# Folding the query and key weights into one product in an attention and mixture-of-experts kernel

## The edit

Since q k' = (x Wq + bq)(Wk' x' + bk), the product Wq Wk' is made once, the queries are x (Wq Wk') + Wk bq, and the transposed input takes the place of the keys. What is left of the key bias is the same for all keys of a row and has no effect on a softmax of the row. Each value tile gets a 129th column, minus the scale times the inner product of the row with Wq bk plus bq bk, and each step makes its shift of the exponential by two ScalarE operations instead of one, that add this column and take it off again. The transposed input gets a tile of its own, in the key tile's place, so the up weights are loaded after the last value product of the first stage. Queries and values of all eight chunks are made in the first stage, with one TensorE bank for queries and two for values. The splitting of the up weights starts at step 11 instead of 20.

```diff
+DV = D + 1
-        wq = sb("wq", [P, D]); wk = sb("wk", [P, D])
+        wqT = sb("wqT", [P, D]); wkT = sb("wkT", [P, D]); wqk = sb("wqk", [P, D]); bqk = sb("bqk", [P, 1])
-        xT = wup
-        qT = sb("qT", [P, T]); kT = sb("kT", [P, T]); vp = sb("vp", [P, TILES * D])
+        qT = sb("qT", [P, T]); xT = sb("xT", [P, T]); vp = sb("vp", [P, TILES, DV])
...
+        FOLDED = 7
-        AHEAD_QKV = 5
-        def early_qkv(c):
-            return range(c * AHEAD_QKV * 3 // CHUNKS, (c + 1) * AHEAD_QKV * 3 // CHUNKS)
-        ROUND_STEP = 20
+        ROUND_STEP = 11
...
             def fold():
...
-                mm(PS[:, 6, 2 * D:3 * D], ident[:], reps[:, 2, :], start=False, stop=True).then_inc(S_fold, 1)
+                mm(PS[:, 6, 2 * D:3 * D], ident[:], reps[:, 2, :], start=False, stop=True)
+                pe.wait_ge(S_pq, 32)
+                pe.wait_ge(S_col, 16)
+                mm(PS[:, 6, 3 * D:4 * D], wqT[:], wkT[:], start=True, stop=True)
+                mm(PS[:, 7, 0:1], wkT[:], cols[:, 0:1], start=True, stop=True)
+                mm(PS[:, 7, 1:2], wqT[:], cols[:, 1:2], start=True, stop=True)
+                mm(PS[:, 7, 2:3], reps[:, 3, :], cols[:, 1:2], start=True, stop=True).then_inc(S_fold, 1)
...
+            def queries(c):
+                pe.wait_ge(S_foldc, FOLDED)
+                if c >= 1:
+                    pe.wait_ge(S_qs, c)
+                mm(PS[:, 4, :], wqk[:], xT[:, c * CH:(c + 1) * CH], start=True, stop=True).then_inc(S_q, 1)
+
+            def values(c):
+                if c >= 1:
+                    pe.wait_ge(S_vs, c)
                 for j in range(CT):
-                    last = mm(PS[:, bank, j * D:(j + 1) * D], xT[:, c * CH + j * P:c * CH + (j + 1) * P], wvo[:], start=True, stop=True)
+                    last = mm(PS[:, 5 + j // 2, j % 2 * DV:(j % 2 + 1) * DV], xT[:, c * CH + j * P:c * CH + (j + 1) * P], wvo[:],
+                              start=True, stop=True)
                 last.then_inc(S_v, 1)
...
             for c in range(CHUNKS):
                 if 1 <= c and c + 1 < CHUNKS:
                     messages(c + 1)
-                for n in early_qkv(c):
-                    if n == 2:
-                        pe.wait_ge(S_foldc, 3)
-                    if n >= 2:
-                        qkv_freed(n - 2)
-                    qkv(n, 4 + n % 2)
+                queries(c)
+                values(c)
                 if c >= 2:
                     local(c - 2)
...
                     mm(score(u % 2, w)[:, c0:c0 + n], qT[:, seq * N + i * P:seq * N + i * P + P],
-                       kT[:, seq * N + c0:seq * N + c0 + n], start=True, stop=c0 + n < w)
+                       xT[:, seq * N + c0:seq * N + c0 + n], start=True, stop=c0 + n < w)
...
-                late_qkv(u)
...
             def store_folded():
                 act.wait_ge(S_fold, 1)
-                ac(wvo[:], PS[:, 6, 0:D], ACT.Copy).then_inc(S_foldc, 1)
+                ac(wqk[:], PS[:, 6, 3 * D:4 * D], ACT.Copy).then_inc(S_foldc, 1)
+                ac(bqk[:], PS[:, 7, 0:1], ACT.Copy).then_inc(S_foldc, 1)
+                ac(wvo[:, 0:D], PS[:, 6, 0:D], ACT.Copy).then_inc(S_foldc, 1)
+                ac(wvo[:, D:DV], PS[:, 7, 1:2], ACT.Copy, scale=-SCALE).then_inc(S_foldc, 1)
...
-                ac(bias_bc[:], PS[:, 6, 2 * D:3 * D], ACT.Copy).then_inc(S_foldc, 1)
+                ac(bias_bc[:, 0:D], PS[:, 6, 2 * D:3 * D], ACT.Copy).then_inc(S_foldc, 1)
+                ac(bias_bc[:, D:DV], PS[:, 7, 2:3], ACT.Copy, scale=-SCALE).then_inc(S_foldc, 1)
...
                 if c == 0:
                     store_folded()
                 silu_messages(c)
-                for n in early_qkv(c):
-                    store_qk(n, 4 + n % 2)
+                store_query(c)
...
             def exps(u):
                 w, slot = W[u], u % 2
                 act.wait_ge(S_top, u + 1)
-                ac(nbias[:, slot:slot + 1], top[:, slot, 0:1], ACT.Copy, scale=-SCALE).then_inc(S_nb, 1)
+                shift = vp[:, tile_of(u), D:DV]
+                ac(nmax[:, slot:slot + 1], top[:, slot, 0:1], ACT.Identity, bias=shift, scale=-SCALE).then_inc(S_nx, 1)
+                act.wait_ge(S_nx, u + 1)
+                ac(nbias[:, slot:slot + 1], shift, ACT.Identity, bias=nmax[:, slot:slot + 1], scale=-1.0).then_inc(S_nb, 1)
                 act.wait_ge(S_nb, u + 1)
...
-                if u == 11:
-                    store_qk(15, 1)
-                    store_qk(16, 3)
...
             for c in range(CHUNKS):
                 preact(c)
-                if c == 1:
-                    dve.wait_ge(S_foldc, 3)
-                for n in early_qkv(c):
-                    if n % 3 == 2:
-                        store_v(n // 3, 4 + n % 2)
+                if c == 0:
+                    dve.wait_ge(S_foldc, FOLDED)
+                store_v(c)
...
-                if u in (13, 15, 17):
-                    store_v(5 + (u - 13) // 2, 1)
                 if ROUND_STEP + ROUND_LAG <= u < ROUND_STEP + ROUND_LAG + EXPERTS:
                     rest_of_up(u - ROUND_STEP - ROUND_LAG)
```

More of the change, by code:

```diff
@@ L73, in build @@
         cols = sb("cols", [P, 4])
-        reps = sb("reps", [P, 3, P])
+        reps = sb("reps", [P, 4, P])
         ident = sb("ident", [P, P])
@@ L82, in build @@
         epsc = sb("epsc", [P, 2])
-        wvo = sb("wvo", [P, D]); w2o = sb("w2o", [P, D]); bias_bc = sb("bias_bc", [P, D])
+        wvo = sb("wvo", [P, DV]); w2o = sb("w2o", [P, D]); bias_bc = sb("bias_bc", [P, DV])
         wr = sb("wr", [P, EXPERTS])
         wup = sb("wup", [P, EXPERTS * 2 * HIDDEN])
-        xT = wup
         wdn = sb("wdn", [P, EXPERTS * HIDDEN])
         xres = sb("xres", [P, TILES, D])
-        qT = sb("qT", [P, T]); kT = sb("kT", [P, T]); vp = sb("vp", [P, TILES * D])
+        qT = sb("qT", [P, T]); xT = sb("xT", [P, T]); vp = sb("vp", [P, TILES, DV])
         spare = sb("spare", [P, EXPERTS * 2 * HIDDEN])
@@ L109, in build @@
         sils = [sil[:], pr[:, 0:2, :].rearrange("p a n -> p (a n)").rearrange("p (w n) -> p w n", n=CH)]
-        top = sb("top", [P, 2, 8]); nbias = sb("nbias", [P, 2]); e8 = sb("e8", [P, 2, 8])
+        top = sb("top", [P, 2, 8]); nmax = sb("nmax", [P, 2]); nbias = sb("nbias", [P, 2]); e8 = sb("e8", [P, 2, 8])
         lsum = sb("lsum", [P, 2]); rl = sb("rl", [P, 4])
@@ L157, in nth @@
             return 16 * (j // RING + 1)
-        ya = qT; yb = kT
+        ya = qT; yb = xT
         st2 = sb("st2", [P, 2, G, 6]); vv2 = sb("vv2", [P, 2, G]); ln2 = sb("ln2", [P, 2, G])
@@ L179, in build @@
         S_init = sem("pads_set"); S_fold = sem("weights_folded"); S_foldc = sem("folded_copied")
-        S_q = sem("q_made"); S_k = sem("k_made"); S_a = sem("a_made"); S_cc = sem("c_made"); S_v = sem("v_made")
-        S_qs = sem("q_stored"); S_ks = sem("k_stored"); S_cs = sem("c_stored"); S_vs = sem("v_stored")
+        S_q = sem("q_made"); S_a = sem("a_made"); S_cc = sem("c_made"); S_v = sem("v_made")
+        S_qs = sem("q_stored"); S_cs = sem("c_stored"); S_vs = sem("v_stored")
         S_pre = sem("preact_made"); S_sil = sem("silu_made"); S_s2 = sem("silu_pairs_summed")
@@ L184, in build @@
         S_base = sem("base_made")
-        S_sc = sem("scores_made"); S_top = sem("top8_found"); S_nb = sem("neg_max_made")
+        S_sc = sem("scores_made"); S_top = sem("top8_found"); S_nx = sem("neg_max_made"); S_nb = sem("exp_shift_made")
         S_ex = sem("exp_made"); S_ls = sem("exp_sum_made"); S_mt = sem("top8_taken"); S_pr = sem("probs_made")
@@ L263, in _ @@
             sp.dma_start(xT[:, 0:CH], io["muT"][:, 0:CH]).then_inc(S_xT[0], 16)
-            for dst, src in ((wq[:], io["Wq"]), (wk[:], io["Wk"])):
+            for dst, src in ((wqT[:], io["WqT"]), (wkT[:], io["WkT"])):
                 sp.dma_start(dst, src).then_inc(S_pq, 16)
@@ L384, in _ @@
             fold()
-            pe.wait_ge(S_pq, 32)
             for c in range(CHUNKS):
@@ L388, in _ @@
                     messages(c + 1)
-                for n in early_qkv(c):
-                    if n == 2:
-                        pe.wait_ge(S_foldc, 3)
-                    if n >= 2:
-                        qkv_freed(n - 2)
-                    qkv(n, 4 + n % 2)
+                queries(c)
+                values(c)
                 if c >= 2:
                     local(c - 2)
-            def late_qkv(u):
-                if u == 11:
[L401 to L421, removed]
             pe.wait_ge(S_c, 16 * CLOADS)
-            qkv_freed(AHEAD_QKV * 3 - 2)
-            qkv_freed(AHEAD_QKV * 3 - 1)
+            pe.wait_ge(S_vs, CHUNKS)
             for s in (S_pre, S_cs):
@@ L433, in scores @@
                 pe.wait_ge(S_qs, seq * 2 + i // CT + 1)
-                pe.wait_ge(S_ks, seq * 2 + i // CT + 1)
-                if u == 20:
-                    qkv_freed(CHUNKS * 3 - 1)
                 for c0 in range(0, w, CH):
@@ L456, in attend @@
                 seq, i = ORDER[u]
-                pe.wait_ge(S_vs, seq * 2 + i // CT + 1)
```

(24 more changed lines are left out.)

## What the kernel has to compute

```python
h = silu(concat(self, 4 neighbours) @ Wm1 + bm1) @ Wm2 + bm2      # local messages, mean over the window
q = mu @ Wq + bq
k = mu @ Wk + bk
v = mu @ Wv + bv
scores = einsum('bnd,bmd->bnm', q, k) / sqrt(D)     # causal mask, top 8 of a row kept
attn = softmax(sparse, axis=-1)
glob = einsum('bnm,bmd->bnd', attn, v)
x = layernorm(mu + concat(local_msgs, glob) @ Wo)
out = layernorm(x + experts(x))
```

## Baseline

| | |
|---|---|
| median of 3 runs | 334.83 us (332.39 to 334.98) |
| the profiled execution | 332.66 us, span 330.8 us |
| TensorE busy | 271.1 us (82% of the span) |
| VectorE busy | 247.8 us (75%) |
| ScalarE busy | 205.7 us (62%) |
| GpSimd busy | 177.6 us (54%) |
| granted TensorE clock, mean | 0.944 of full speed |
| shares of the chain that ended last | TensorE 44%, VectorE 16%, issue 14%, GpSimd 10%, ScalarE 7% |

### Profiler output for the unedited kernel

One profiled execution on the slowest core, in us unless ns is written; L12 is line 12 of the kernel. 1 busy time (PEld: TensorE's weight loads), 2 busy tenths in 40 slices (PEclk: granted clock), 3 DMA queues, 4 the chain that ended last, 5 costly groups with the idle time before them and its releaser, 6 DMA issues.

```text
span 330.8 us, 7232 instructions
## 1 busy us (share of the span) xinstructions
PE 271.1 (82%) x1654; PEld 206.3 (62%) x1654; DVE 247.8 (75%) x957; ACT 205.7 (62%) x564; POOL 177.6 (54%) x173
## 2 busy tenths in 40 slices
PE   4998958989997979797887999989999999992000
PEld 1554545668785657585774867778888888881000
DVE  0558659998776999989983677887777777872295
ACT  2657866567686778586756476545666565652096
POOL 0596880000044657054737555777777777775470
PEclk9999999999999999799997899999999999998555
DMA  6950000000001711010104442114444431110885
GB/s 213 365 173 2 0 0 2 2 0 2 1 26 42 263 63 54 11 33 32 44 24 117 124 106 66 58 58 116 113 120 128 120 88 48 45 52 17 303 300 159
DMA packets 26076, 28.87 MB, mean 87 GB/s; under 512 B 5029, under 2 KB 20647, under 8 KB 25652
## 3 DMA queue, kind: packets, MB, share of 16 engines
q1 hardware_dynamic: 20196, 17.28, 17.4%
q0 software_dynamic: 4848, 10.60, 9.9%
q10 hardware_dynamic: 992, 0.53, 0.6%
HBM read 17.27 MB, written 11.58 MB: 87 GB/s over the span
## 4 chain that ended last, share of the span: by engine, by line
PE 44%; DVE 16%; issue 14%; POOL 10%; ACT 7%; DMA 4%; SPq 2%; DVEq 0%; ACTq 0%; POOLq 0%
PE PS L557 8%; PE PS L537 6%; POOL spare L1316 6%; PE PS L539 5%; PE PS L538 4%; PE PS L464 4%; PE PS L546 4%; POOL spare L1320 3%; PE PS L439 2%; PE PS L527 2%; DVE pr L913 2%; ACT kT L826 2%; DMA wup<-in_muT 2%; PE PS L451 2%; POOL expert_out L1356 2%
## 5 line engine op out<-in xcount | busy, mean ns | idle before, releaser
L1343 POOL DMA_INDIRECT buckets<-rows,posi x64 | 64.6, 1010 | 89.9 <-DVE posi L1023 72.3
L764 ACT ACTIVATE sg<-PS 128x256 f32<-128x256 f32 x71 | 27.3, 385 | 35.2 <-PE PS L539 33.0
L1356 POOL DMA_INDIRECT expert_out<-sil,xg x39 | 38.3, 983 | 19.4 <-DVE sil L1148 9.4
L1129 DVE TENSOR_TENSOR hh<-PS,sg 128x256 f32<-128x256 f32 x71 | 30.1, 424 | 23.7 <-ACT sg L764 23.3
L557 PE MATMUL PS<-wdn,hT 128*128 x284 | 44.7, 280 | 0.7 <-DVE sil L1148 0.6
L464 PE MATMUL PS<-vp,pT 128*128 128x128 f32 x288 | 39.7, 285 | 4.1 <-DVE xres L925 3.5
L439 PE MATMUL PS<-kT,qT 128*128 128x512 f32 (+3 forms) x96 | 36.9, 494 | 3.4 <-ACT kT L652 2.7
L464 PEld LDWEIGHTS PS<-vp,pT 128*128 128x128 f32 x288 | 36.0, 198 | 6.0 <-issue 4.6
L557 PEld LDWEIGHTS PS<-wdn,hT 128*128 128x128 f32 x284 | 37.7, 193 | 1.7 <-issue 1.3
L1356 POOL DMA_INDIRECT expert_out<-pr,ex x32 | 31.4, 983 | 9.7 <-issue 7.3
L537 PE MATMUL PS<-spare,xgl 128*128 x71 | 35.4, 499 | 0.9 <-DVE hh L1129 0.2
(11 more groups left out here) (176 smaller groups left out, 624.4 us busy)
## 6 DMA issues: line engine op xcount, KB each, us to landing
xg<-buckets SPq DMA_DIRECT2D x39, 65.5 KB, 1.9
ex<-buckets SPq DMA_DIRECT2D x32, 65.5 KB, 1.9
xres<-in_mu POOLq DMA_DIRECT2D x1, 2048.0 KB, 12.2
wup<-in_wupT SPq DMA_DIRECT2D x1, 2048.0 KB, 8.2
qT<-expert_out SPq DMA_DIRECT2D x8, 256.0 KB, 5.1
kT<-expert_out SPq DMA_DIRECT2D x8, 256.0 KB, 5.7
out<-kT SPq DMA_DIRECT2D x8, 256.0 KB, 2.3
wup<-in_muT SPq DMA_DIRECT2D x1, 1024.0 KB, 9.2
```

The lines of the kernel that those rows point to most:

```text
L764: ac(sg[:, j % 2, :], PS[:, 1 + j % 2, HIDDEN:2 * HIDDEN], ACT.Silu).then_inc(S_si, 1)
L1129: tt(hh[:, j % 2, :], PS[:, 1 + j % 2, 0:HIDDEN], sg[:, j % 2, :], ALU.mult).then_inc(S_h, 1)
L1343: gp.indirect_dma_start(buckets, bass.IndirectOffsetOnAxis(ap=posi[:, g % SLOTS, k, t:t + 1], axis=0), rows[:, g % SLOTS, t, k, :], None). ...
L1356: gp.indirect_dma_start(ydram, bass.IndirectOffsetOnAxis(ap=row_of(j)[:, D:D + 1].bitcast(I32), axis=0), out_of(j), None, bounds_check=PAI ...
```

## Measured

Run time went up by 1.3%.

The changed kernel takes 337.56 us in the median of 7 runs (336.35 to 337.99), the kernel before 334.66 us beside it (332.39 to 335.43). The ratio is 1.0134, with a 95% interval from 1.0099 to 1.0168: 1.3% slower, some 4.5 us (0.0134 x 334.66); the two medians lie 2.9 us apart. A ratio compares fast runs alone, those within 1.5% of the fastest of their kernel, while a median takes in all runs, so the two can differ. The profiled execution spans 335.7 us, 4.9 more than that of before.

The account below looks back on a forecast made before the run. It took the folded-weight copies to bound the start, VectorE and TensorE in turns the attention steps, TensorE the expert stage. Terms 2.2 - 7.6 + 3.5 - 4 + 2 = -3.9 us gave 331 us, range 327 to 336.

Parts of the forecast that it names:

- The second shift operation: Attention steps: extra ScalarE operation, 0.20 us, 32 times, mostly hidden while VectorE takes out the eight largest; charged 2 us.
- The start: First 50 us: four more copies and products start the pipeline 1.4 us later, TensorE's extra unit 0.9 us; charged 2.2 us.
- The late units: Chain from 86 to 112 us: removing nine units saves 7.6 us; VectorE's moved rounding pieces give back 3.5 us.
- The gain where the splitting had stood: Steps from 128 to 161 us: taking 5.9 us of rounding pieces off busy VectorE should save about 4 us.
- untouched expert stage: After the attention steps: expert stage untouched and bound by TensorE, so the gain should reach the end; no term of its own.
- The strongest way to the other side: Moved pieces find no VectorE gap, extra operation delays exponentials, first stage ends 4 us later: 338 us; chance of slower 0.13.
- A rival: Steps 15 to 21: half clock from 115 to 122 us loses the gain; filling TensorE should give 333.5 to 336 us.

## Looking back

### Why the prediction was wrong

The prediction was 331 us, range 327 to 336, from a sum of -3.9 us; measured were 337.56 us, by the ratio +4.5 us. The main cause of the slowdown is the second ScalarE operation for the shift of the exponential. With one operation in the place of the two, the changed kernel went from 1.0134 of the time before to 0.9975 (0.9929 to 1.0021); in a version with another order of the first stage it went from 1.0096 to 0.9946. Both are 5 us of some 333, 3 to 7 by the intervals. The forecast gain was missing as well: without this operation the sum was -5.9 us, and 0.9975 is -0.8.

**The second shift operation was charged 2 us and costs some 5.** Two things were wrong in this step. Its price was taken from the operation of before, 0.20 us, which has a constant for its bias. The new ones take a column of the value tile and a column made just before: 287 and 294 ns each, and the second waits for the first. In one step of the trace the exponential starts 0.54 us after the first shift operation, with one operation 0.23 us after it (112.29 - 111.75 on the chain, 109.99 - 109.76 in the profile with one operation; by the first operation's recorded start, 111.65, it is 0.64 us). ScalarE is busy 12.3 us longer with two operations than with one, 0.38 us in each of 32 steps. The Trainium skill, page ScalarE: Activation LUTs, section What ACT_TABLE_LOAD costs, states an operand's price of this kind: 186 ns, and 0.833 ns for each element of a row, for an operation with constant scale and bias, about 93 ns more for each column operand. The trace agrees within some 15 ns, with 196 ns for the one and 287 to 294 ns for the others.

The second mistake was to let the operation hide behind VectorE's removal of the eight largest in all but short steps. Up to step 8 it is hidden (at step 8 the exponential starts 1.58 us after the first shift operation with two operations and with one). From step 9 on, in 16 of 23 steps, the exponential starts 0.64 to 0.66 us after it, with one operation mostly 0.23 us; steps 9, 10, 25 and 26, with six or seven tiles of keys, are among them. The change also moved the splitting into steps 11 to 20, and the prediction counted VectorE's eight pieces of it and not ScalarE's eight (the rounding), 5.7 us in all. On the chain from step 0 to step 31 the shift operations hold 3.5 us of the changed kernel and 0.3 us both before and with one operation, the rounding pieces 2.5 us, against 0.5 and 1.2, and all of ScalarE 21.4 us, against 6.3 before and 11.4 with one operation. So an engine with 64% of the span set the time of these steps. In single profiles the price is lower, 3.7 and 3.4 us: the spans of both pairs, with two operations and with one, lie 5.7 us apart, but 2.0 and 2.3 us of that stood at step 0 already, where the profiles with two operations had the slower start of TensorE that is told below.

**The start was charged 2.2 us; step 0 comes 3.4 to 5.8 us late.** That four more copies and products stand ahead of the pipeline was right: the last folded copy ends 3.6 us later in the profile, of which 1.8 us are two products that ran at half the pace in that execution. What was left out is the order of VectorE's program: the window sum of the second chunk follows the first value store, which now waits for the folded weights. It started at 18.68 us, before at 10.63. In the seven profiles with the folded weights step 0 came 3.35 to 5.81 us late, and 3.35 to 3.63 in the three that keep this order and have TensorE's quick start. The delay then grew by another 1.1 to 2.3 us up to step 10 in the five profiles in which the granted clock stood at half for a part of 48 to 60 us; in the two in which it was 1.00 there, it grew by 0.3 us at most. No run varied this clock alone. Two new orders of the stage restored the first sums and not its end (last GpSimd sum at 50.05 and 49.29 us, 50.39 in the changed kernel, 45.03 before). What an on-time first stage would be worth at the end is therefore argued from the traces, not shown; and what sets the stage's pace after a reorder was not settled.

**The late units, with the splitting in their place, gave 0.7 us and not 4.1.** Removing the nine units (query, key and value products of the last three chunks, in steps 11 to 16) was put at 7.6 us, with 3.5 us given back by the moved splitting. From step 10 to step 21 the delay fell by 0.7 us with one shift operation (5.68 to 4.97), and grew by 3.0 with two (6.68 to 9.71). Which of the two terms was mis-sized stays open. With the splitting left at step 20 the delay fell by 3.9 us (5.06 to 1.17), but in a kernel that still had both shift operations, so that the units alone may be worth more. And with two operations the splitting made 6.9 us of difference in these steps (-3.9 to +3.0), where 3.5 were charged, the fall of the clock that is told below included. No run had one shift operation and the splitting at step 20.

**The gain where the splitting had stood was right**: put at 4 us, it was 3.5 with one shift operation (4.97 to 1.44 from step 21 to 31), 2.7 with two. Moving the splitting was about even, as forecast: with it back at step 20 the kernel stood at 1.011 (1.0019 to 1.0201).

The account, by the profile with one operation: 5.7 us are lost up to step 10 (2.2 were charged), 4.2 gained in the steps from there to step 31 (8.1 were forecast), and 2.2 more come back from step 31 to the end, a term that the prediction, with its untouched expert stage, didn't have and that no run explains. That makes -0.8 us, and with 5 for the second operation +4.2, beside 4.5 measured. So close a sum is in part luck, as each term is from one execution. The strongest way to the other side had been named, with 338 us: the extra operation and a first stage that ends late. It was given a chance of 0.13, too little for two terms that were both charged well under what they cost.

A rival fell as well: TensorE, without the late units busy for only 3.92 of 8 us, had half the clock for some 7 us afterwards. With empty products in the place of the units the clock stayed full, and the kernel still stood at 1.012 (1.0037 to 1.0202). So it isn't the main cause, though this interval leaves room for a part of up to 3 us.

### What to carry to other kernels

Price a small operation by the row of one with the same kinds of operands, add its handover to the one that waits for it, and look for the stretch in which its engine ends last: 0.4 us in each of 32 steps, on an engine with 64% of the span, cost some 5 us. Follow moved work on every engine that has a share of it: here the moved pieces met the extra operation on ScalarE in the same steps, and only VectorE's pieces had been counted. When products are folded ahead of a pipeline, follow each engine's program order behind the fold: a store that waits for folded weights holds back everything that stands after it on its engine. Before the share of a line on the chain is booked as a gain, ask what stands beside it and would end last next: of 7.6 us less 3.5, 0.7 came.

### What the runs showed of the hardware

TensorE's start is a matter of the execution. With the same code up to there, the first message product of the second chunk took 2.08 us in the changed kernel and 1.12 us with one shift operation, and the first GpSimd sum started at 17.77 against 15.77 us, though the records give a granted clock of 1.00 in both from 7 to 10 us. Lines of the chain of the changed kernel, then of the one with one operation:

```profile
8.87 2.08 PE PS L354 x2
10.95 1.71 PE PS L357 x2
```

```profile
8.99 1.12 PE PS L354 x2
10.12 0.86 PE PS L357 x2
```

In the eight profiles this product took 1.12 us four times, 1.29 once and 2.07 to 2.09 three times. This alone makes 2 us between profiles, as much as some of the effects looked for.

The time of an execution of the kernel before goes with its mean granted clock, loosely: one with 0.946 took 330.54 us, one with 0.921 took 335.43, and four with 0.931 took 333.16 to 334.41. In the seven runs of the changed kernel it doesn't show (0.929 took 336.35 us, 0.936 took 337.99). Differences of 2 us between single profiles should be read by step, and tested by the medians of several runs.
